# Attention results stored contiguously and taken apart by later loads, first role's query tiles in alternating order, branches in another order

**Profiler page.** How to read it: one execution, slowest core, us unless ns; L and a number is a source line. 1 busy time by engine, 2 the same in 40 slices (tenths; PEclk the granted TensorE clock), 3 DMA queues, 4 the chain that set the end, 5 groups by cost and what they waited for, 6 DMA issues and landing times.

```text
span 2693.7 us, 39955 instructions; the slowest of 8 cores (2614.7 to 2693.7 us)
## 1 busy us (share of the span) xinstructions
PE 2596.6 (96%) x15046; PEld 1465.6 (54%) x15046; DVE 872.0 (32%) x1425; ACT 553.9 (21%) x819; POOL 125.7 (5%) x232
## 2 busy tenths in 40 slices
PE   5999999999999999999689999999999999999998
PEld 2645544444444444444346666666666666666665
DVE  1234263657677675767570000000000000000000
ACT  2100000444444444444450000000000000000000
POOL 1000000000000000000000000000000000000000
PEclk9999999999999999999899999999999999999999
DMA  9988486633333443323748777777768877776773
GB/s 161 172 180 165 66 168 124 127 59 69 52 74 69 76 79 60 69 51 74 121 89 203 149 141 143 142 138 146 142 138 193 178 141 149 143 151 136 155 141 71
DMA packets 219481, 330.42 MB, mean 123 GB/s; under 512 B 130528, under 2 KB 184416, under 8 KB 194656
## 3 DMA queue, kind: packets, MB, share of 16 engines
q0 software_dynamic: 42976, 219.58, 48.0%
q1 hardware_dynamic: 176288, 108.00, 14.1%
HBM read 493.60 MB, written 41.68 MB: 199 GB/s over the span
## 4 chain that ended last, share of the span: by engine, by line
PE 91%; DMA 3%; issue 2%; DVE 2%; SPq 1%; ACT 0%; DVEq 0%; POOL 0%; ACTq 0%; another core or an unknown queue 0%; POOLq 0%
PE pt L905 45%; PE pt L759 23%; PE pt L717 6%; PE pt L699 5%; PE pt L792 4%; PE pt L857 4%; DMA wk<-wk 1%; PE pt L869 1%; DMA sc_a<-aout 1%; SPq L603 1%; DMA r_attnT<-sc_a 1%; PE pt L912 1%; PE pt L813 1%; DVE rinv L1167 1%; PE pt L656 0%
## 5 line engine op out<-in xcount | busy, mean ns | idle before, releaser
L759 PE MATMUL pt<-r_xn,wqb 128*128 128x512 bf16 (+1 forms) x3072 | 658.0, 369 | 0.1
L905 PE MATMUL pt<-r_attnT,wr 128*128 128x352 bf16 (+1 forms) x4096 | 636.7, 316 | 3.2 <-DMA r_attnT<-sc_a 3.2
L905 PE MATMUL pt<-r_xn,wr 128*128 128x352 bf16 (+1 forms) x4096 | 636.0, 316 | 0.0
L905 PEld LDWEIGHTS pt<-r_attnT,wr 128*128 128x128 bf16 x4096 | 401.2, 98 | 228.2 <-issue 3.5
L905 PEld LDWEIGHTS pt<-r_xn,wr 128*128 128x128 bf16 x4096 | 401.0, 98 | 225.6 <-issue 0.9
L759 PEld LDWEIGHTS pt<-r_xn,wqb 128*128 128x128 bf16 x3072 | 302.8, 99 | 333.9 <-issue 13.7
L1204 DVE TENSOR_TENSOR res<-osum,res 128x352 f32<-128x352 f32 (+1 forms) x128 | 63.1, 533 | 1212.7 <-ACT osum L1362 1212.4
L1167 DVE RECIPROCAL rinv<-rinv 128x128 f32<-128x128 f32 (+1 forms) x384 | 317.6, 871 | 76.5 <-ACT rinv L1328 64.9
L1338 ACT ACTIVATE r_pb<-pt 128x1024 bf16<-128x1024 f32 (+2 forms) x336 | 292.8, 878 | 156.2 <-PE pt L792 114.0
L1362 ACT ACTIVATE osum<-pt,bias_s 128x352 f32<-128x352 f32 (+1 forms) x128 | 64.7, 557 | 1211.9 <-PE pt L912 1211.9
L792 PE MATMUL pt<-r_qb,r_kb 128*128 128x512 bf16 (+1 forms) x624 | 176.8, 359 | 21.5 <-ACT r_pb L1338 18.3
(11 more groups left out here) (103 smaller groups left out, 960.5 us busy)
## 6 DMA issues: line engine op xcount, KB each, us to landing
wr<-kern POOLq DMA_DIRECT2D x64, 1024.0 KB, 8.8
wr<-wo POOLq DMA_DIRECT2D x64, 1024.0 KB, 9.5
wqb<-wq POOLq DMA_DIRECT2D x32, 1024.0 KB, 9.9
res<-xo SPq DMA_DIRECT2D x96, 176.0 KB, 8.1
out<-res SPq DMA_DIRECT2D x96, 176.0 KB, 8.2
xt<-xtok SPq DMA_DIRECT2D x48, 256.0 KB, 3.8
r_xn<-xo POOLq DMA_DIRECT2D x8, 1440.0 KB, 13.9
sc_a<-aout SPq DMA_DIRECT2D x88, 128.0 KB, 2.8
```

Source lines behind the costliest of these rows:

```text
L759: mm = t.matmul(bank[:, 0:wide(c)], wqb[slot][:, dc, :], xn[:, dc, cols(c)], start=(dc == 0), stop=(dc == 31))
L905: mm = t.matmul(obank[r % 8][:, 0:a1 - a0], wr[R.pslot[w % 4]][:, dc, :], rhs, start=(m == 0 and dc == 0), stop=False)
```

**Old kernel.**

| what | value |
|---|---|
| time, median of 3 runs | 2699.44 us (2694.47 to 2702.92) |
| the profiled execution: time, and span of its slowest core (core 4, role 0) | 2695.31 us, 2693.7 us |
| spans of roles 0, 1, 2, 3 (cores 4 to 7) | 2693.7, 2650.1, 2615.9, 2643.3 us |
| mean granted TensorE clock of the same four | 0.988, 0.995, 0.994, 1.000 |
| TensorE matmul busy on core 4 | 2596.6 us (96%) |
| VectorE, ScalarE busy | 872.0 us (32%), 553.9 us (21%) |
| TensorE idle before its first matmul | 28.8 us |
| stores `sc_a<-aout` on core 4 | 88 of 128 KB and 8 of 32 KB, median 2.8 and 2.1 us from issue to landing |
| loads `r_attnT<-sc_a` on core 4 | 8 of 736 KB and 8 of 704 KB, median 9.5 and 22.1 us |
| loads of a block of weights in the output stage | 1024 KB each, 64 of `kern` and 64 of `wo`, median 8.8 and 9.5 us |

**Reference program.**

```python
xn = _layernorm(x, axis=-1)
# attention: 32 query heads, 8 key/value heads, head size 128, causal
qkv = jnp.einsum('bsd,od->bso', xn, w_qkv)
q, k = rope(q), rope(k)
scores = jnp.where(causal, einsum('bhqd,bhkd->bhqk', q, k) / sqrt(128), min)
out = softmax(scores) @ v
attn = jnp.einsum('bso,do->bsd', out, w_o)
# ffn: one dense 4096 x 4096 matrix plus two low-rank terms (rank 32),
# one of them picked by gate for each of 8 groups of 1024 tokens
ffn = xn @ kernel + bias + (xn @ A_eff.T) @ B_eff.T + (xn @ A_s.T) @ B_s.T
return x + attn + ffn
```

**Patch.** Four things are edited. The scratch tensor `sc_a` loses its head axis: a tile's result is stored in the order in which it lies in `aout`, so each partition's part is one run of 4 x 128 elements (1024 bytes) and not four runs of 128. The loads to `attnT` put heads and tokens in their places: for each pair of round and head, `pieces` gives the stretches of tiles; a stretch of equal whole tiles takes four DMAs (one for each head, elements of 256 bytes), a single or partial tile takes one. Role 0 has three pieces in its first round (one tile of 32 tokens, five whole tiles, half a tile: 6 DMAs) and two in its second (half a tile, five whole tiles: 5 DMAs), where it had one DMA. Role 0 takes its tiles in the order 11, 0, 10, 1, 9, 2, 8, 3, 7, 4, 6, 5, so the tile of 32 tokens comes first, and the tiles' tokens are put in that order in the inputs too. The nested branches of TensorE, VectorE and ScalarE test for the roles 0, 1, 3 and leave 2, where they tested for 3, 2, 1 and left 0 (VectorE's and ScalarE's edits are the same as the one of TensorE shown). `own_diag` now writes tile by tile.

```diff
@@ -43,6 +43,10 @@
         for kt in range(self.T0 // 128, self.E):
             lo, hi = max(self.T0, 128 * kt), min(self.T1, 128 * kt + 128)
             self.own.append((kt, lo - 128 * kt, hi - lo))
+        if no == 0:
+
+            self.own = [self.own[i] for i in (11, 0, 10, 1, 9, 2, 8, 3, 7, 4, 6, 5)]
+        self.tokens = [t for kt, off, w in self.own for t in range(128 * kt + off, 128 * kt + off + w)]
         self.N = len(self.own)
         self.o = [sum(w for _, _, w in self.own[:i]) for i in range(self.N + 1)]
         E, N = self.E, self.N
@@ -213,6 +217,31 @@
             if b <= s < b + m:
                 return j
         return -1
+
+    def lora_runs(self, i0, i1):
+
+        runs = []
+        for i in range(i0, i1):
+            second = self.own[i][0] // 8 > self.T0 // 1024
+            if runs and runs[-1][2] == second:
+                runs[-1] = (runs[-1][0], self.o[i + 1], second)
+            else:
+                runs.append((self.o[i], self.o[i + 1], second))
+        return runs
+
+    def pieces(self, z):
+
+        lo, hi = self.rounds[z]
+        out = []
+        for i in range(self.N):
+            m0, m1 = max(lo - self.o[i], 0), min(hi - self.o[i], self.own[i][2])
+            if m0 >= m1:
+                continue
+            if out and (m0, m1) == out[-1][2:] == (0, self.own[i][2]) and self.own[i - 1][2] == m1:
+                out[-1] = (out[-1][0], out[-1][1] + 1, m0, m1)
+            else:
+                out.append((i, 1, m0, m1))
+        return out
 
     def last_step(self, tile):
         return (tile // self.N) * self.ST + self.last[tile % self.N]
@@ -259,7 +288,7 @@
 
     sc_k = dram("sc_k", [4, 2, 128, S], BF16, kind="Internal").ap()
     sc_v = dram("sc_v", [KVH, 128, 32, HD], BF16, kind="Internal").ap()
-    sc_a = dram("sc_a", [KVH, 128, 4, NTOK], BF16, kind="Internal").ap()
+    sc_a = dram("sc_a", [KVH, 128, 4 * NTOK], BF16, kind="Internal").ap()
 
     stack = ExitStack()
 
@@ -572,8 +601,8 @@
             def store_a(tile):
                 s.wait_ge(s_norm, tile + 1)
                 o, w = R.o[tile % N], R.own[tile % N][2]
-                s.dma_start(out=sc_a[tile // N, :, :, o:o + w],
-                            in_=aout[tile % 2][:, 0:4 * w].rearrange("p (h m) -> p h m", h=4)).then_inc(a_st[tile % 2], 16)
+                s.dma_start(out=sc_a[tile // N, :, 4 * o:4 * (o + w)], in_=aout[tile % 2][:, 0:4 * w]
+                            ).then_inc(a_st[tile % 2], 16)
 
             s.wait_ge(s_pass, R.NP)
             for z in range(2):
@@ -600,7 +629,17 @@
                 n = N * (k + 1)
                 for y in range(2):
                     s.wait_ge(a_st[y], 16 * ((n + 1 - y) // 2))
-                s.dma_start(out=attnT[:, 4 * k:4 * k + 4, 0:b - a], in_=sc_a[k, :, :, a:b]).then_inc(at_ld[k], 16)
+                for i, nt, m0, m1 in R.pieces(z):
+                    o, w = R.o[i], R.own[i][2]
+                    src = sc_a[k, :, 4 * o:4 * (o + nt * w)].rearrange("p (i h m) -> p i h m", i=nt, h=4)
+                    o0 = o + m0 - a
+                    if nt == 1:
+                        s.dma_start(out=attnT[:, 4 * k:4 * k + 4, o0:o0 + m1 - m0], in_=src[:, 0, :, m0:m1]
+                                    ).then_inc(at_ld[k], 16)
+                    else:
+                        for hd in range(4):
+                            s.dma_start(out=attnT[:, 4 * k + hd, o0:o0 + nt * w].rearrange("p (i m) -> p i m", i=nt),
+                                        in_=src[:, :, hd, :]).then_inc(at_ld[k], 16)
 
             s.wait_ge(s_av, NS)
             s.wait_ge(s_rw, NQ)
@@ -900,7 +939,7 @@
                             elif r == 6:
                                 t.wait_ge(s_rcp, TK)
                         if m == 1 and b == 0 and c == 0 and dc % 4 == 0:
-                            t.wait_ge(at_ld[dc // 4], 16 * (z + 1))
+                            t.wait_ge(at_ld[dc // 4], 16 * sum(1 if p[1] == 1 else 4 for y in range(z + 1) for p in R.pieces(y)))
                         rhs = attnT[:, dc, a0 - lo:a1 - lo] if m else xn[:, dc, a0:a1]
                         mm = t.matmul(obank[r % 8][:, 0:a1 - a0], wr[R.pslot[w % 4]][:, dc, :], rhs,
                                       start=(m == 0 and dc == 0), stop=False)
@@ -1014,12 +1053,12 @@
                 if k >= 2:
                     v.wait_ge(s_ob, k - 1)
                 dst = diag[k % 2][:].rearrange("p a m -> p (a m)")
-                for i, n, w in R.runs[c]:
-                    kt, off, _ = R.own[i]
+                t0, nt = R.chunks[c]
+                for i in range(t0, t0 + nt):
+                    kt, off, w = R.own[i]
                     o = R.o[i] - R.ctok[c][0]
-                    op = v.tensor_tensor(dst[:, o:o + n * w].rearrange("p (a m) -> p a m", a=n),
-                                         ident[:, off:off + w].unsqueeze(1).to_broadcast([128, n, w]),
-                                         of[:, kt:kt + n].unsqueeze(2).to_broadcast([128, n, w]), ALU.mult)
+                    op = v.tensor_tensor(dst[:, o:o + w], ident[:, off:off + w], of[:, kt:kt + 1].to_broadcast([128, w]),
+                                         ALU.mult)
                 op.then_inc(s_dgo, 1)
 
             def own_copy(k):
@@ -1300,14 +1339,13 @@
             def evict_ax(c):
 
                 lo, n = R.ctok[c][0], wide(c)
+                t0, nt = R.chunks[c]
                 a.wait_ge(s_qmm, R.GAX + c + 1)
                 if c == 0:
                     a.wait_ge(s_axz, 1)
-                cut = min(max((R.T0 // 1024 + 1) * 1024 - R.T0 - lo, 0), n)
-                if cut > 0:
-                    a.copy(ax96[0:32, lo:lo + cut], p_q[0:32, 0:cut])
-                if cut < n:
-                    a.copy(ax96[32:64, lo + cut:lo + n], p_q[32:64, cut:n])
+                for a0, a1, second in R.lora_runs(t0, t0 + nt):
+                    p0 = 32 if second else 0
+                    a.copy(ax96[p0:p0 + 32, a0:a1], p_q[p0:p0 + 32, a0 - lo:a1 - lo])
                 a.copy(ax96[64:96, cols(c)], p_q[64:96, 0:n]).then_inc(s_qev, 1)
 
             def evict_b(oc):
@@ -1414,46 +1452,46 @@
         def _(t):
             role = t.alloc_register("role")
             t.reg_load(role, i_role[0:1, 0:1])
-            with t.If_eq(role, 3):
-                programs[3][2](t)
+            with t.If_eq(role, 0):
+                programs[0][2](t)
             with t.Else():
-                with t.If_eq(role, 2):
-                    programs[2][2](t)
+                with t.If_eq(role, 1):
+                    programs[1][2](t)
                 with t.Else():
-                    with t.If_eq(role, 1):
-                        programs[1][2](t)
+                    with t.If_eq(role, 3):
+                        programs[3][2](t)
                     with t.Else():
-                        programs[0][2](t)
+                        programs[2][2](t)
 
...
     stack.close()
     return nc
@@ -1537,9 +1575,9 @@
             xg[a * D:(a + wd) * D] = per_batch[b][:, a:a + wd].reshape(
                 nx, 32 // nx, 128, wd).transpose(0, 2, 1, 3).reshape(-1)
             cs_kv[g, :, :, :wd] = np.stack([cos2[:, a:a + wd], sin2[:, a:a + wd]], 1)
-        owntok = np.arange(R.T0, R.T1)
+        owntok = np.asarray(R.tokens)
         xo = np.zeros((D, NTOK), np.float32)
-        xo[:, :R.NT] = per_batch[b][:, R.T0:R.T1]
+        xo[:, :R.NT] = per_batch[b][:, owntok]
         xo = cont(xo.reshape(8, 4, 128, NTOK).transpose(0, 2, 1, 3))
         cs_q = np.zeros((128, 2, NTOK), np.float32)
         cs_q[:, :, :R.NT] = np.stack([cos2[:, owntok], sin2[:, owntok]], 1)
```

More of the change, by code:

```diff
@@ L1431, in _ @@
             v.reg_load(role, i_role[0:1, 0:1])
-            with v.If_eq(role, 3):
-                programs[3][3](v)
+            with v.If_eq(role, 0):
+                programs[0][3](v)
             with v.Else():
-                with v.If_eq(role, 2):
-                    programs[2][3](v)
+                with v.If_eq(role, 1):
+                    programs[1][3](v)
                 with v.Else():
-                    with v.If_eq(role, 1):
-                        programs[1][3](v)
+                    with v.If_eq(role, 3):
+                        programs[3][3](v)
                     with v.Else():
-                        programs[0][3](v)
+                        programs[2][3](v)
         @block.scalar
@@ L1446, in _ @@
             s.reg_load(role, i_role[0:1, 0:1])
-            with s.If_eq(role, 3):
-                programs[3][4](s)
+            with s.If_eq(role, 0):
+                programs[0][4](s)
             with s.Else():
-                with s.If_eq(role, 2):
-                    programs[2][4](s)
+                with s.If_eq(role, 1):
+                    programs[1][4](s)
                 with s.Else():
-                    with s.If_eq(role, 1):
-                        programs[1][4](s)
+                    with s.If_eq(role, 3):
+                        programs[3][4](s)
                     with s.Else():
```

(2 more changed lines are left out.)

**Outcome.** Change in run time: +0.99%.

The changed kernel takes 2725.88 us (median of 4 runs, 2725.23 to 2726.78) against 2699.58 us before (also a median of 4): a ratio of 1.0099, 95% interval 1.0082 to 1.0117. It is slower by about 26 us. The profiled executions differ by 31.5 us on core 4 (2725.2 against 2693.7 us), and both cores of role 0 still set the end.

What follows compares the result with a forecast made beforehand. The prediction took TensorE, 96% busy on role 0, to bound the kernel. From 2699 us it took 32 for the heads, added 15 for the loads and took 4 for the branches: about 2678 us, range 2648 to 2716.

Steps and rivals of the forecast that it cites:

- the 32 us of the new store and order: Eight heads on role 0: alternating few and many keys plus quarter-count store runs recover idle time and clock, 32 us gained.
- The way to lose that it named as the strongest: Both rounds' 256-byte loads take twice as long, TensorE waits 25 us each, clock falls: about 2722 us; slower overall 0.25.
- the 36 us of gain by heads and branches: Whole forecast gain: 32 us from the eight heads and 4 us from the branch order at the start.
- the loads' term: Loads to attnT, both rounds: 88 DMAs at 1.39 us median issue outlast the covering blocks; 15 us lost in sum.
- The step that failed in the gain, last head: Last head: late-store stall vanishes, regaining 18 of 20.7 us idle time and about 6 us of clock.
- The step that failed in the gain, the seven heads before: Seven heads before the last: smaller waits of the same kind vanish, about 8 us gained.
- The branches: Kernel start: new branch order may start TensorE some us sooner, though loads bind right behind; 4 us gained.

**Why the prediction was wrong: the loads to attnT cost twice their price, and the 32 us of the new store and order came as 2.**

The forecast was 2678 us, faster; the kernel takes 2725.9 us, outside the range that ended at 2716. It had two large terms, and both failed: 15 us of loss by the loads, which was 30.3, and 32 us of gain in the eight heads, of which 1.7 came. The way to lose that it named as the strongest, loads that take twice the time of before and 25 us of waiting in each round, is by its kind what happened. Its 2722 us are near the measured time by luck: it kept the 36 us of gain by heads and branches, of which nothing was left in sum, and took some 59 us for the loads and the clock, where 30.3 were measured; the two errors cancel for the most part.

**The main cause of the slower kernel.** The loads that take the attention results apart move runs of 256 bytes (some 64 and 128) where they moved 1472 and 1408. With the loads alone put into long runs (the same bytes, but heads and tokens then lie in the wrong places) and all the rest of the change kept, the kernel takes 0.9987 of the time before (interval 0.9974 to 1.0000), against 1.0099 for the whole change. In the trace the stretch up to the first output grew from 10.4 to 25.8 us in the first round and the one between the rounds from 52.2 to 67.1 us: 30.3 of the 31.5 us on core 4. A packet of 256 bytes takes a DMA engine 18.5 ns on average and one of 1472 bytes 66 ns, so 13.8 against 22 bytes in a ns. The packets of the loads rise from 4096 in a round to 28672 and 24576. The engines are full in both kernels while a round is loaded (shares 0.99 to 1.01 before, 1.00 and 0.94 after) and share that time with the weights: 55 and 61 us from first issue to last landing, where it was 31 and 46, while the blocks that cover it last 42 us.

The Trainium skill, in "DMA: Bandwidth & Descriptors", section "Why small descriptors are slow (HBM only)", tells of a fixed overhead of about 3 cycles for each packet, which makes 27% for 256 bytes. The trace agrees in direction, and its price is higher: a byte in a 256-byte packet took 1.6 times that of one in a 1472-byte packet (18.5/256 against 66/1472 ns).

**The step that failed in the loss: the loads' term.** The prediction multiplied 88 DMAs by the median issue of 1.39 us, which filled 67 and 56 us of the queue, found 17 and 6 us of waiting beyond the 50 us that cover the loads, and then took 15 us in sum, in the belief that part of an issue's time was queueing. The issues came as 50.2 and 55.2 us and the waits as 9.8 and 13.8, 23.7 in sum, and the stretches lost 30.3. The sum of the waits was near by chance: an issue in the changed kernel has a median of 0.53 us, and with 16 DMAs in 256-byte runs one of 7.3, so an issue's time can't be carried to DMAs of another size. Packets times the time of a packet, over the 16 engines, comes nearer by a cause that the runs bear out: 30.0 and 26.8 us for the loads of the two rounds, where it was 16.8 and 16.3, so 24 us more. With 16 DMAs and 256-byte runs (the results then reach the wrong tokens) the load stretches lost 21.6 us; with 88 DMAs and 1280-byte runs they lost 8.1 us on core 4 and 12.0 on core 0, part of that still small packets. So run length is most of it; how much the number of DMAs costs by itself was not separated.

**The clock behind the waits was left out of the sum.** The nine waits for attnT came with 17 us at 1.2 GHz in each round (before, none in the first and 3.4 us in the second). While the loads of the first round arrive late:

```profile
1414.00:1446.00 32.00, 32.00 (x207) 20.09 (x206) 0.00 (x0) 0.00 (x0) 1.58 (x3) 1.00 0.96 177
1446.00:1472.00 26.00, 16.17 (x71) 7.80 (x69) 0.00 (x0) 0.00 (x0) 0.53 (x1) 0.69 1.05 220
```

The four covering blocks run at full clock; then TensorE is busy 16.2 of 26 us at 0.69. Each head group's 8 matmuls are followed by a wait for the next group, as the timeline of TensorE shows (start, length, in brackets the idle time ahead):

```profile
1459.08 2.61 PE L944 MATMUL pt<-r_attnT,wr 128*128 128x384 bf16 x8 [7.28 <-DMA r_attnT<-sc_a]
1462.47 2.61 PE L944 MATMUL pt<-r_attnT,wr 128*128 128x384 bf16 x8 [0.78 <-DMA r_attnT<-sc_a]
1466.00 2.61 PE L944 MATMUL pt<-r_attnT,wr 128*128 128x384 bf16 x8 [0.92 <-DMA r_attnT<-sc_a]
1469.47 2.61 PE L944 MATMUL pt<-r_attnT,wr 128*128 128x384 bf16 x8 [0.85 <-DMA r_attnT<-sc_a]
```

The waits grew by 9.8 and 10.6 us in the two rounds, the stretches by 15.4 and 14.9. The difference, some 10 us in sum, is about what the lower clock cost.

**The step that failed in the gain, last head: a stall removed was counted as time won.** The stall by a late store did vanish (13.6 us of VectorE and 12.5 us of TensorE at once before; neither after), but from head 7 to the first matmul on attnT the kernel gained 10.0 us where 24 were forecast. From 1290 to 1412 us TensorE's waits for masks rose from 7.0 to 13.3 us and those for row sums from 4.7 to 8.7, so part of the idle time came back behind VectorE. And it was the contiguous store that removed the stall, not the order: with ascending tiles and the contiguous store that stretch takes 131.6 us and VectorE waits at most 0.4 us for a store; with the new order and the store as before it takes 141.4 to 145.8 us and VectorE still waits 8.5 to 13 us at once; before it took 145.1. The new order takes some 3.4 us of the gain back (135.0 against 131.6).

**The step that failed in the gain, the seven heads before: forecast 8 us faster, measured 8.3 us slower.** The order is the cause: with ascending tiles they take 821.4 us, with the new order 829 to 832 in every kernel that kept the fillers in place. The trace puts most of TensorE's waits there (31.5 us over the seven heads, 17.6 before) at the steps 37 to 41 (26.8 us, 10.7 before), where no Q projection fills in. Before, the tile of 32 tokens lay there; now wide tiles do, and TensorE waits for masks and row sums. That this is the cause was not shown: moving the fillers six steps later took these waits away and brought 36 us of others at step 4, with heads of 123 us. It stays open.

**The branches: forecast 4 us, measured none.** TensorE starts 19 us sooner (at 9.8 us, before at 28.8), and then waits 19.3 us for the first loads of x. The Q projection starts at 400.2 us against 398.6.

In sum, on core 4: 1.8 (start) + 8.3 (seven heads) - 10.0 (last head and the covering blocks) + 15.4 + 14.9 (loads) + 1.2 (the rest) = 31.6 us. The prediction had -4, -8, -24 and +15. Of the 53 us between the two sums, the gain in the heads accounts for 30, the loads for 15 and the start for 6.

**What to carry to other kernels.**

A layout change between a store and a load only moves the short runs from one side to the other: ask on which side they stand beside other traffic, and begin with packets times the packet time on full DMA engines; DMAs times an issue time read from another shape misled here. Short runs in the stores cost this kernel about 0.5% through one late store (1.0043 with the old store, 0.9987 with the contiguous one, both with loads in long runs), and short runs in the loads 1.1% (0.9987 to 1.0099), in two bursts that TensorE stands waiting for. And when a change joins parts, price each with what it needs: the contiguous store gains only where the loads need not take its results apart. With the loads that do, and tiles in ascending order, the kernel still takes 1.0034 of the time before, and the new order makes it 1.0099. Of the 20 us that the new order adds on core 4, 10.3 lie in the seven heads, 3.4 in the last one and 5.6 in the load stretches.

A stall that is taken away is worth what the next wait behind it leaves: here 10 us came of a stretch that was counted for 24.

**What the runs showed of the hardware that was not expected.**

- How long the SP queue takes to issue a round's loads goes with the packets, not with the number of DMAs alone. For the first round's same bytes the issues add up to 3.3 us with 1024 packets in 8 DMAs, 8.6 us with 4096 in 8 (19.4 in another kernel), 43.9 us with 23552 in 8, and 50.2 us with 28672 in 48. The median issue was 0.53 us for loads of 160 KB, and 7.3 us for loads of 736 and 704 KB in 256-byte runs.
- Reading short runs lowered the rate of full DMA engines from 295 to 190 GB/s while the first round was loaded, weights included.
- Short waits in a row cost more than their own length: in the first round 9.8 us of waits came with 17.1 us at 1.2 GHz, and the stretch grew by 15.4 us.
